# Projections by units over resident tokens, rotation by VectorE from PSUM, and ternary down weights made during attention

### What is the reference?

```python
xn = layernorm(x)
q = rope((xn @ Wq).reshape(b, s, 16, 256))       # rotates pairs (2j, 2j+1) of the 256 columns
k = rope((xn @ Wk).reshape(b, s, 4, 256))        # out = re*cos - im*sin, re*sin + im*cos
v = (xn @ Wv).reshape(b, s, 4, 128)
# each head: two causal softmaxes over halves of q and k (128 columns each)
energy = einsum('bqhad,bkhad->bahqk', qd, kd)
scores = softmax(energy / sqrt(128))
diff = softmax(scores[:, 0] - lam * scores[:, 1])
s = (rms(diff @ v) * rms_w * (1 - LAM_INIT)) @ Wo
# feed-forward: Hadamard transform, 8-bit activations, ternary weights
wq(w) = clip(round(w / mean(abs(w))), -1, 1) * mean(abs(w))
h = square(relu(quant(fwht(xn)) @ wq(w_up).T))
g = silu(quant(fwht(h)) @ wq(w_down).T)
out = x + s * g
```

### Which lines change?

The host gives the weights of queries and keys as 20 units of 256 columns (the key and four heads of each group), even columns before odd ones. All 2048 tokens are loaded once and stay in SBUF; each unit is multiplied by four chunks of tokens, 2 x 16 matmuls each. DVE reads both results from PSUM, multiplies each by cosine and sine, and subtracts and adds. The values are made with the tokens as the stationary operand, so that they are not turned, and stay in SBUF through attention. ScalarE keeps the copies of the values and the scaling of the ternary tiles of the up weights. The ternary tiles of the down weights are made in attention, 128 tiles of 128 x 512, by two DVE operations at every second step.

```diff
+def _units(wq, wk):
+
+    out = []
+    for gr in range(KVH):
+        for w in [wk[:, gr * 256:(gr + 1) * 256]] + [wq[:, h * 256:(h + 1) * 256]
+                                                     for h in range(4 * gr, 4 * gr + 4)]:
+            w = np.concatenate([w[:, 0::2], w[:, 1::2]], axis=1)
+            out.append(w.reshape(16, 128, 256).transpose(1, 0, 2))
...
-        _project(nc, sem, dve, locals())
         with ExitStack() as pa:
+            vg = pa.enter_context(nc.sbuf_tensor("vg", [128, 16, 512], BF16))
+            _project(nc, sem, dve, vg, locals())
             attT = pa.enter_context(nc.sbuf_tensor("attT", [128, H * T], BF16))
-            _attention(nc, sem, dve, attT, locals())
+            _attention(nc, sem, dve, attT, vg, locals())
             _wo(nc, sem, attT, locals())
         _ffn(nc, sem, dve, locals())
...
+        xn = sb("xn", [128, 16, T], BF16)
+        wu = [sb(f"wu{i}", [128, 16, 256], BF16) for i in range(4)]
+        wvs = sb("wvs", [128, 16, 512], BF16)
+        cosT, sinT = sb("cosT", [128, T]), sb("sinT", [128, T])
+        r1, r2, r3, r4 = ([sb(f"r{k}{i}", [128, 512]) for i in range(2)] for k in range(1, 5))
+        qk = [sb(f"qk{i}", [128, 2, T], BF16) for i in range(2)]
+        w32 = [sb(f"w32{i}", [128, 1024]) for i in range(4)]
+        w8i = [sb(f"w8i{i}", [128, 1024], I8) for i in range(4)]
+        w8t = [sb(f"w8t{i}", [128, 1024], W8) for i in range(4)]
+        pt = lambda n: ph.enter_context(nc.psum_tensor(n, [128, 512], F32))
+        psP = [[pt(f"psP{i}{k}") for k in range(2)] for i in range(3)]
+        psV = [pt(f"psV{i}") for i in range(2)]
...
+        NU, NP, NJ = 20, 80, 64
+        SLOTS = [("p", p) for p in range(8)] + [("v", i) for i in range(8)] + \
+            [("p", p) for p in range(8, NP)]
...
+            return 1 + j * 85 // NJ
...
+                tokens(0)
+                e.dma_start(out=cosT[:, :], in_=g["cosd"][:, :]).then_inc(tab, 16)
+                e.dma_start(out=sinT[:, :], in_=g["sind"][:, :]).then_inc(tab, 16)
+                for c in range(1, 4):
+                    tokens(c)
+                for j in range(NJ):
+                    load(j)
+                    if j >= 4:
+                        save(j - 4)
+                for j in range(NJ - 4, NJ):
+                    save(j)
+                for i in range(4):
...
+                load(0)
+                load(1)
+                for q in range(4):
+                    e.dma_start(out=wvs[:, 4 * q:4 * q + 4, :],
+                                in_=wv[:, 4 * q:4 * q + 4, :]).then_inc(vl, 16)
+                load(2)
+                load(3)
+                for u in range(NU):
+                    if u + 4 < NU:
+                        load(u + 4)
+                    e.wait_ge(rope, 4 * (u + 1))
+                    e.dma_start(out=qk_h[u], in_=qk[u % 2][:, :, :]).then_inc(st[u % 2], 16)
...
+                def project(p):
+                    u, c = p // 4, p % 4
+                    if c == 0:
+                        e.wait_ge(ul[u % 4], 64 * (u // 4 + 1))
+                    if u == 0:
+                        e.wait_ge(xl[c], 64)
+                    for part, free in enumerate((fa, fb)):
+                        if p >= 3:
+                            e.wait_ge(free, p - 2)
+                        for k in range(16):
+                            op = e.matmul(psP[p % 3][part][:, :], wu[u % 4][:, k, part * 128:(part + 1) * 128],
+                                          xn[:, k, c * 512:(c + 1) * 512], start=(k == 0), stop=(k == 15))
+                        op.then_inc(pj, 1)
+                def tokens_v(i):
+                    if i == 0:
+                        e.wait_ge(vl, 64)
+                    if i >= 2:
+                        e.wait_ge(ve, i - 1)
+                    for k in range(16):
+                        op = e.matmul(psV[i % 2][:, :], xn[:, k, i * 128:(i + 1) * 128], wvs[:, k, :],
+                                      start=(k == 0), stop=(k == 15))
+                    op.then_inc(vm, 1)
...
+                def ternary(j):
+                    e.wait_ge(tl[j % 4], 16 * (j // 4 + 1))
+                    if j >= 4:
+                        e.wait_ge(tc8, j - 3)
+                    e.activation(w8i[j % 4][:, :], w32[j % 4][:, :], AF.Copy,
+                                 scale=g["rwsu"][:, :]).then_inc(td, 1)
...
+                            e.wait_ge(vm, n + 1)
+                            e.copy(out=vg[:, n, :], in_=psV[n % 2][:, :]).then_inc(ve, 1)
+                    while j < NJ and due(j) <= s:
+                        ternary(j)
+                        j += 1
...
+                def rotate(p):
+                    u, c, b = p // 4, p % 4, p % 2
+                    (A, B), sl = psP[p % 3], slice(c * 512, (c + 1) * 512)
+                    e.wait_ge(pj, 2 * p + 1)
+                    e.tensor_tensor(r1[b][:, :], A[:, :], cosT[:, sl], AO.mult)
+                    e.tensor_tensor(r3[b][:, :], A[:, :], sinT[:, sl], AO.mult).then_inc(fa, 1)
+                    e.wait_ge(pj, 2 * p + 2)
+                    e.tensor_tensor(r2[b][:, :], B[:, :], sinT[:, sl], AO.mult)
+                    e.tensor_tensor(r4[b][:, :], B[:, :], cosT[:, sl], AO.mult).then_inc(fb, 1)
+                    if c == 0 and u >= 2:
+                        e.wait_ge(st[u % 2], 16 * (u // 2))
+                    e.wait_ge(fb, p + 1)
+                    e.tensor_tensor(qk[u % 2][:, 0, sl], r1[b][:, :], r2[b][:, :], AO.subtract)
+                    e.tensor_tensor(qk[u % 2][:, 1, sl], r3[b][:, :], r4[b][:, :], AO.add).then_inc(rope, 1)
...
+                    if j >= 4:
+                        e.wait_ge(ts[j % 4], 16 * (j // 4))
+                    to = w8t[j % 4][:, :].rearrange("p (o k c) -> p k o c", o=2, k=4)
+                    src = w8i[j % 4][:, :].rearrange("p (k o c) -> p k o c", k=4, o=2)
+                    e.tensor_scalar(to, src, 1.0, -1.0, AO.min, AO.max, saturate=False).then_inc(tc8, 1)
+                e.wait_ge(tab, 32)
+                j = 0
+                for s, (kind, i) in enumerate(SLOTS):
+                    if kind == "p":
+                        if i >= 2:
+                            e.wait_ge(rope, i - 1)
+                        rotate(i)
+                    while j < NJ and due(j) <= s - 1:
+                        clip(j)
+                        j += 1
+                for j in range(j, NJ):
+                    clip(j)
...
+                def unit(to, u, landed):
+                    for half in range(2):
+                        e.dma_start(out=to[64 * half:64 * half + 64, :].rearrange("r (c t) -> r c t", c=2),
+                                    in_=qk_h[u].rearrange("(c r) f t -> f r c t", c=2)[half]
+                                    ).then_inc(landed, 16)
+
+                def head(h):
                     gr = h // 4
                     if h % 4 == 0:
                         if gr >= 2:
-                            e.wait_ge(av, 16 * (gr - 1))
-                        p = gr % 2
-                        e.dma_start(out=kg[p][:, :],
-                                    in_=kT_h[:, 2 * gr * T:(2 * gr + 2) * T]).then_inc(kvl[p], 16)
-                        e.dma_start(out=vg[p][:, :],
-                                    in_=v_h[:, gr * T:(gr + 1) * T]).then_inc(kvl[p], 16)
+                            e.wait_ge(en[1], first[64 * (gr - 1)])
+                        unit(kg[gr % 2], 5 * gr, kvl[gr % 2])
                     if h >= 2:
                         e.wait_ge(en[1], first[16 * (h - 1)])
-                    e.dma_start(out=qh[h % 2][:, :],
-                                in_=qT_h[:, 2 * h * T:(2 * h + 2) * T]).then_inc(ql[h % 2], 16)
+                    unit(qh[h % 2], 5 * gr + h % 4 + 1, ql[h % 2])
+
+                def load(j):
+                    if j >= 2:
+                        e.wait_ge(td, j - 1)
+                    e.dma_start(out=w32[j % 2][:, :],
+                                in_=g["wdnT"][j // 4 * 128:j // 4 * 128 + 128, j % 4 * 512:j % 4 * 512 + 512]
+                                ).then_inc(tl[j % 2], 16)
+
+                def save(j):
+                    e.wait_ge(tc8, j + 1)
+                    e.dma_start(out=wd8[:, j % 4, j // 4, :], in_=w8t[j % 2][:, :]).then_inc(ts[j % 2], 16)
+
+                head(0)
+                load(0)
+                load(1)
+                for h in range(16):
+                    if h + 1 < 16:
+                        head(h + 1)
+                    for j in range(8 * h, 8 * h + 8):
+                        save(j)
+                        if j + 2 < 128:
+                            load(j + 2)
+                for i in range(2):
+                    e.wait_ge(ts[i], 16 * 64)
...
+                def ternary(j):
+                    e.wait_ge(tl[j % 2], 16 * (j // 2 + 1))
+                    e.tensor_scalar(w8i[j % 2][:, :], w32[j % 2][:, :], g["rwsd"][:, :], 1.0,
+                                    AO.mult, AO.min).then_inc(td, 1)
```

(195 more changed lines are left out.)

26 lines of the change are left out of this document (5 added, 21 removed).

### What does the profiler show before the change?

How to read it: one execution, slowest core, us unless ns; L and a number is a source line. 1 busy time by engine, 2 the same in 40 slices (tenths; PEclk the granted TensorE clock), 3 DMA queues, 4 the chain that set the end, 5 groups by cost and what they waited for, 6 DMA issues and landing times. The chain is left out here.

```text
span 4055.5 us, 49825 instructions; the slowest of 8 cores (4028.6 to 4055.5 us)
## 1 busy us (share of the span) xinstructions
PE 2844.2 (70%) x13952; PEld 1321.0 (33%) x13952; DVE 2081.6 (51%) x2925; ACT 1909.5 (47%) x3532; POOL 1061.5 (26%) x1716
## 2 busy tenths in 40 slices
PE   1445034745736776676767767669989899999998
PEld 1222011322313333333333333334434344444444
DVE  5788203414414444666666666650015985584660
ACT  3222013524525445988989888871123333414221
POOL 0000594182281111222232323220000022040133
PEclk9667576877978888988899999889999999999999
DMA  8875876686676554010100000004222135243254
GB/s 260 274 246 188 167 77 134 170 117 171 166 105 167 162 159 135 11 38 11 38 12 22 27 22 12 12 4 92 59 73 76 50 90 167 89 143 89 86 171 146
DMA packets 339775, 429.47 MB, mean 106 GB/s; under 512 B 155185, under 2 KB 245810, under 8 KB 326194
## 3 DMA queue, kind: packets, MB, share of 16 engines
q1 hardware_dynamic: 210738, 304.57, 25.6%
q0 software_dynamic: 128768, 121.70, 14.6%
HBM read 375.82 MB, written 81.79 MB: 113 GB/s over the span
## 5 line engine op out<-in xcount | busy, mean ns | idle before, releaser
L865 ACT ACTIVATE eb<-psE 128x1024 bf16<-128x1024 f32 (+7 forms) x768 | 585.1, 770 | 21.2 <-PE psE L803 14.6
L799 PE MATMUL psE<-kg,qh 128*128 128x512 bf16 (+3 forms) x1280 | 372.6, 379 | 309.3 <-ACT eb L865 279.4
L1187 PE MATMUL psU<-fxq,upw 128*128 128x512 bf16 x2048 | 464.2, 381 | 21.2 <-DMA upw<-wu_h 21.1
L652 PE MATMUL psP<-xns,wqst 128*128 128x512 bf16 x2048 | 469.7, 394 | 0.0
L1227 PE MATMUL psD<-dnw,K 128*128 128x512 fp8e4 x2048 | 450.4, 382 | 17.2 <-ACT gb L1294 8.5
L723 DVE TENSOR_TENSOR m1b<-Xc,ctab 128x512 f32<-128x512 f32 x160 | 110.6, 691 | 489.2 <-ACT Xs L696 279.1
L1381 POOL TENSOR_TENSOR gb<-gb,fsx 128x512 f32<-128x512 f32 x64 | 93.4, 1459 | 988.7 <-ACT gb L1294 952.6
L876 ACT ACTIVATE P<-eb,R 128x128 bf16<-128x128 bf16 (+15 forms) x256 | 307.2, 1200 | 61.2 <-DVE eb L919 52.0
L928 DVE COPY PT<-psPT 128x1024 bf16<-128x1024 bf16 (+7 forms) x384 | 193.0, 530 | 257.8 <-PE psPT L814 248.7
L652 PE MATMUL psP<-xns,wkst 128*128 128x512 bf16 x512 | 120.9, 396 | 284.9 <-ACT Xs L696 167.1
L1311 DVE TENSOR_TENSOR fW<-fW 128x1024 f32<-128x1024 f32 x32 | 39.2, 1225 | 510.9 <-ACT fW L1249 509.4
(11 more groups left out here) (156 smaller groups left out, 4874.6 us busy)
## 6 DMA issues: line engine op xcount, KB each, us to landing
wst<-wupT POOLq DMA_DIRECT2D x32, 1024.0 KB, 10.8
wst<-wdnT POOLq DMA_DIRECT2D x32, 1024.0 KB, 7.6
xns<-xnT_h SPq DMA_DIRECT2D x256, 128.0 KB, 4.2
w<-wupT SPq DMA_DIRECT2D x64, 512.0 KB, 5.1
w<-wdnT SPq DMA_DIRECT2D x64, 512.0 KB, 5.6
upw<-wu_h SPq DMA_DIRECT2D x128, 256.0 KB, 2.7
dnw<-wd_h SPq DMA_DIRECT2D x64, 512.0 KB, 4.4
xt<-x SPq DMA_DIRECT2D x16, 1024.0 KB, 11.8
```

Source lines behind the costliest of these rows:

```text
L652: op = e.matmul(psP[n % 4][:, :], w[:, col + ec * 128:col + (ec + 1) * 128], xns[xp][:, ec * 512:(ec + 1) * 512], start=(ec == 0), stop=(e ...
L799: op = e.matmul(psE[c][:, b4 * 128:(b4 + k) * 128], qp[:, c * T + qt * 128:c * T + (qt + 1) * 128], kp[:, col:col + k * 128], start=True, ...
L865: e.activation(eb[c][t % (4 - c)][:, b * 128:(b + nb) * 128], psE[c][:, 0:nb * 128], AF.Exp, scale=ISQ, accum_out=Za[:, a:a + 1]).then_inc ...
L1187: op = e.matmul(psU[n % 2][:, :], upw[n % 3][:, f, :], xq[:, f, :], start=(f == 0), stop=(f == 15))
```

### How fast was the old version?

| What | Value |
|---|---|
| Time, median of 3 runs | 4041.53 us (4040.4 to 4042.81) |
| The profiled execution's own time | 4057.06 us |
| Its span on the slowest core | 4055.5 us (cores 4028.6 to 4055.5) |
| Busy: TensorE, DVE, ScalarE, GpSimd | 70%, 51%, 47%, 26% |
| HBM read, written | 375.82 MB, 81.79 MB |
| TensorE busy, granted clock, 1000 to 1200 us (projections) | 111.13 us of 200, 0.79 |
| TensorE busy, granted clock, 2000 to 2400 us (attention) | 280.83 us of 400, 0.92 |
| TensorE busy, granted clock, 2800 to 4055 us (Wo, feed-forward) | 1187.31 us of 1255, 0.98 |

### What did the forecast say?

The prediction took TensorE to set the projections' pace and ScalarE attention's: 4041.5 - 381 (waits) - 35 (slow matmuls) - 25 (first wait) + 35 (tokens) + 35 (attention) = about 3670 us, range 3595 to 3760.

### Faster or slower?

New time over old: 0.8976, so faster.

| | before | after |
|---|---|---|
| Time, median | 4042.17 us | 3630.14 us |
| Span of the profiled core | 4055.5 us | 3629.8 us |

The ratio is 0.8976, 95% interval 0.8958 to 0.8993. In some executions a part of the cores ran at a lower granted clock: ratios leave these out (the medians of four above do not), stage figures are of cores that kept their clock, and a single time of an experiment is its lowest.

The account below looks back on a forecast made before the run.

Parts of the forecast that it names:

- TensorE's 381 us of waits for ScalarE: Projections: the change removes 381 us of TensorE's waits, 213.7 us for value copies and 167.1 us for PSUM to be emptied.
- That three copies and the turning of values hold TensorE up: Projections: ScalarE's value copy before turning costs TensorE 213.7 us, its three copies emptying PSUM 167.1 us; the change removes both.
- 616 us for 2816 matmuls: Projections: TensorE sets the pace at 616 us, removing 381 us of waits and some 35 us of slow matmuls.
- 4.1 us of work for 32 matmuls: Projections: DVE's six operations per 32 matmuls take 4.1 us against TensorE's 7.0 us, so DVE does not set the pace.
- The first wait shortened by 25 us: Before the projections: the 117.8 us wait for a whole group's weights loses about 25 us, as one unit is enough.
- 35 us added for tokens arriving during the work: Projections: 8.4 MB of tokens and the first units arrive while TensorE works, estimated to add 35 us.
- 35 us added in attention: Attention: 128 more tiles cost DVE at most 177 us, mostly fitting its idle time; 35 us added for short causal steps.
- The way to a slower kernel, DVE waiting for 128 loads: Attention: in-order DVE waits 5.6 us for each new load, 717 us, giving about 4350 us; chance of slower 0.03.

### Why was the prediction right or wrong?

The time, 3630 us against 3670 us forecast, fell in the range. The main cause of the gain: TensorE's 381 us of waits for ScalarE in the projections went to nothing, and the projections took 633.6 us in place of 1032.7 us. The forecast had this size right; the reason that it gave was in the main wrong. The size came out because the change takes ScalarE out of the path of queries and keys, whatever it was that made ScalarE late; that the reason did not matter was luck.

- **That three copies and the turning of values hold TensorE up (wrong as the main cause).** For 262 of the 381 us ScalarE was waiting itself, 156 us for DVE, which waited for stores, and 106 us for loads of ternary tiles; it was at work for 112 us. The kernel before, with all copies and turns kept, took 3884 us once the weight loads were issued between the stores, and 3788 us once the ternary tiles were also taken four result tiles later. So some 250 us of the 412 us can be had from order alone: stores stood behind 97 us of load issues on GpSimd, and ternary loads behind 16 token loads on SyncE. Turning the values two tiles later, on top of that, changed nothing (3786 us): the wait moved from the turn to the emptying of PSUM. In SyncE's queue the trace shows 16 token loads issued only when the chunk that held their buffer was done, at 1376.24 us, and the ternary load, next in the program, after the last of them, at 1385.30 us. The Trainium skill's page "DMA: Bandwidth & Descriptors", in the section on the anatomy of one DMA on the GpSimd path, says that DMA engines do not wait on semaphores, and that any such wait is done on the issuing sequencer before dispatch; this trace agrees.
- **What held the rest of the projections (open in part).** With both changes of order they still took 779.5 us, 146 us more than in the changed kernel: 125 us of waits for ScalarE and 42 us more of TensorE's work, its 64 turns among it, at a granted clock of 0.92 against 0.98, less the 20 us that the changed kernel alone waited for tokens. Weights in 8 KB rows took 39 us of the 146 us away. Here the prediction's reason has a part: in the 125 us ScalarE was at work for 94 us and waited for ternary tiles for 25 us, and in the kernel with the later turn it worked for 427 us, waited some 330 us for ternary tiles and 9 us for TensorE in 778 us. How much its copies alone, or its waits alone, cost there was not tried. In the changed kernel with all ternary tiles put back into the projections ScalarE waited 253 us for their loads, and TensorE for no engine, the projections taking 636.3 us. That DVE's reading of PSUM in ScalarE's place, and not the larger number of buffers or the tokens kept in SBUF, cut this link is argued from these runs; it was not tried alone.
- **616 us for 2816 matmuls (right).** 613.3 us were measured, at a granted clock of 0.98 over the projections, against 651.8 us of TensorE's work at 0.82 before. DVE, at 4.1 us of work for 32 matmuls as forecast, was never waited for.
- **The first wait shortened by 25 us (mis-sized).** It fell by 71.3 us, from 117.8 to 46.5 us: before, GpSimd issued the first group's 176 loads one by one from 440 to 546 us.
- **35 us added for tokens arriving during the work (mis-sized).** It was one wait of 20.3 us. These two terms, 46 and 15 us, are where the forecast was too slow.
- **35 us added in attention (right).** Attention became 41.4 us longer. With the ternary tiles taken out of it again it took 1127.2 us against 1123.2 us before the change, so their work there, two DVE operations a tile, is the cause. These took 131.9 us; about a third reached ScalarE, which waited 19.5 us more for DVE and 18.1 us more for the sum of squares. This part of the change cost time: with the down weights made in the projections again the kernel took 3592 us.
- **The way to a slower kernel, DVE waiting for 128 loads (did not occur).** DVE had no idle time ahead of the scaling of a tile; two tiles ahead were enough for loads that landed in 3.3 us.

### What carries over to other kernels?

A wait that the profile puts down to an engine is to be followed one step further: what was that engine doing in just those microseconds? Here two waits named ScalarE, and for 262 of 381 us ScalarE stood waiting for a store or a load issued late, in one in-order queue behind a burst of others; a better order gave more than half the gain with every copy and turn kept. An engine that empties PSUM does badly to wait for transfers of side work as well: some 250 us of such waits cost TensorE nothing once queries and keys were emptied elsewhere. And side work goes where its engine has slack: the down weights cost 41 us in attention and about 3 us in the projections.

### What did the runs show of the hardware that was not expected?

Larger loads with longer rows show in the DMA engines' share more than in the rate. Between 550 and 950 us the kernel with 512-byte weight rows moved 204 to 213 GB/s at a share of 0.88 to 1.03, and the one with 8 KB rows 204 to 221 GB/s at 0.78 to 0.84. The Trainium skill's page "DMA: Bandwidth & Descriptors", section "Bandwidth", says that transfers under 64 KB are dominated by descriptors; the 176 loads of a group here were of 32 KB each, and with 11 larger ones in their place the projections took 39 us less, which agrees in kind, though row length and number of loads were changed together.
